# A layer loop written out as straight code, with loads, constants, a second bank and dispatches moved

## The edit

The loop of steps 6 to 13 becomes straight code for every engine, so the step number is a constant everywhere and the extra semaphore increments (`hold`) become plain waits. SyncE issues the small loads first, then x and the attention weights, then the bias rows as soon as VectorE has split them, then the expert weights and the zeros. VectorE makes the constants in step 0, unit 4, not in step 1, unit 0. The buffers t_cos and t_sin are doubled in every step; in step 2 alone, odd chunks of qkv use the bank score[2], and each chunk is issued one turn earlier. The filler matmuls write another bank, and eight of them in step 1 become one. In the last step GpSimd dispatches four of its eight picks ahead of the rms scale and four behind it.

```diff
-            for n in range(FIRST):
+            for n in range(SEQS + 4):
                 iteration(n, n % 2)
-            with eng.Fori(0, (LAST + 1 - FIRST) // 2) as j:
-                for par in range(2):
-                    iteration(j * 2 + (FIRST + par), par)
-            for n in range(LAST + 1, SEQS + 4):
-                iteration(n, n % 2)
+        def chunk_bank(n, c):
+            return score[2] if n == 2 and c % 2 == 1 else side_q
...
-            start_loads(m, sp, ["x_loaded", "small_loaded", "attn_loaded", "moe_loaded"])
-            for j in range(TAIL):
-                row = EXPERTS * REGION + j * P
-                sp.dma_start(m["xs"][row:row + P, :], m["zeros"][:]).then_inc(m["tail_zeroed"], 16)
+            start_loads(m, sp, ["small_loaded", "x_loaded", "attn_loaded"])
             sp.wait_ge(s["part"], 5)
             for k in range(3):
                 sp.dma_start(m["bias3"][k:k + 1, :], part[:, k, :]) \
                     .then_inc(s["bias_in"], 16)
+            start_loads(m, sp, ["moe_loaded"])
+            for j in range(TAIL):
+                row = EXPERTS * REGION + j * P
+                sp.dma_start(m["xs"][row:row + P, :], m["zeros"][:]).then_inc(m["tail_zeroed"], 16)
...
-                after(pe, s["qk_out"], N * CHUNKS + c)
+                dst = chunk_bank(n, c)
+                after(pe, s["qk_out"], N * CHUNKS + c - (1 if n == 2 else 0))
...
-                        keep_clock(8 if n == 1 and u == UNITS - 2 else 1)
+                        keep_clock(1, turned[0] if n < 3 else score[2])
...
+                    if n == 2 and u == 0:
+                        qkv(n, par, 0)
+                    if n == 2 and u % 2 == 0 and u < UNITS - 2:
+                        qkv(n, par, u // 2 + 1)
+                    elif n != 2 and u % 2 == 0:
                         qkv(n, par, u // 2)
...
-                after(v, s["qk_ps"], N * CHUNKS + c)
+                after(v, s["qk_ps"], N * CHUNKS + c - 1)
...
-                hold(v, s["x1"], O + 1, s["held_v"])
+                v.wait_ge(s["x1"], O + 1)
...
-                    if isinstance(n, int) and n == 1 and u == 0:
+                    if n == 0 and u == 4:
                         constants()
...
-                    if u < TPS * TOPK // 2:
+                    if u < (TPS * TOPK // 2 if n < SEQS + 3 else 2):
                         send(n, par, u)
                     for stage in side.get(u, []):
                         stage(n, par)
+                    if n == SEQS + 3 and u == 4:
+                        send(n, par, 2)
+                        send(n, par, 3)
```

More of the change, by code:

```diff
@@ L253, in layers @@
         hn, hT = sb("hn", [P, TPS, D]), sb("hT", [P, TOK])
-        t_cos, t_sin = sb("t_cos", [P, 512]), sb("t_sin", [P, 512])
+        t_cos, t_sin = sb("t_cos", [P, 2, 512]), sb("t_sin", [P, 2, 512])
         qT = sb("qT", [P, 2, PAIRS, TOK])
@@ L283, in layers, with run @@
             "proj_ps xx x2 ss rms2 h2 h2_ps h2T gate_ps glog top w_in wexp wrec idx idxf hot picked rank_ps "
-            "place prod masksum slotf slot x_sum held_v held_p").split()
+            "place prod masksum slotf slot x_sum").split()
         s = {n: ctx.enter_context(nc.semaphore("l_" + n)) for n in names}
         block = ctx.enter_context(nc.Block())
-        FIRST, LAST = 6, SEQS - 3
         def live(k):
-            return not isinstance(k, int) or 0 <= k < SEQS
-        def run(eng, iteration):
-            for n in range(FIRST):
+            return 0 <= k < SEQS
+        def run(iteration):
+            for n in range(SEQS + 4):
                 iteration(n, n % 2)
-            with eng.Fori(0, (LAST + 1 - FIRST) // 2) as j:
-                for par in range(2):
-                    iteration(j * 2 + (FIRST + par), par)
-            for n in range(LAST + 1, SEQS + 4):
-                iteration(n, n % 2)
+        def chunk_bank(n, c):
+            return score[2] if n == 2 and c % 2 == 1 else side_q
         def tile_of(q, t):
@@ L344, in scores @@
                     pe.wait_ge(s["qk_out"], A * CHUNKS + 4)
-                if u == 6:
+                if u == 6 or (u == 2 and A == 0):
                     pe.wait_ge(s["qk_out"], A * CHUNKS + CHUNKS)
@@ L522, in qkv @@
                     pe.wait_ge(s["hT"], N + 1)
-                if isinstance(n, int) and n == 2 and c == 0:
+                if n == 2 and c == 0:
                     pe.wait_ge(m["attn_loaded"], ATTN_LOADS * 16)
@@ L526, in qkv @@
                     pe.wait_ge(s["bias_in"], 3 * 16)
-                after(pe, s["qk_out"], N * CHUNKS + c)
-                bias(side_q[:], part * 512, (part + 1) * 512)
-                mm(side_q[:], hT[:, t * P:(t + 1) * P], m["wqkv"][:, part * 512:(part + 1) * 512],
+                dst = chunk_bank(n, c)
+                after(pe, s["qk_out"], N * CHUNKS + c - (1 if n == 2 else 0))
+                bias(dst[:], part * 512, (part + 1) * 512)
+                mm(dst[:], hT[:, t * P:(t + 1) * P], m["wqkv"][:, part * 512:(part + 1) * 512],
                    start=False, stop=True).then_inc(s["qkv_ps"], 1)
@@ L539, in qk_turn @@
                 for k in range(2 if c < 2 else 4):
-                    ins = tr(side_q[:, k * P:(k + 1) * P], t_cos[:, k * P:(k + 1) * P], ident[:])
+                    ins = tr(chunk_bank(n, c)[:, k * P:(k + 1) * P], t_cos[:, c % 2, k * P:(k + 1) * P], ident[:])
                 ins.then_inc(s["qk_ps"], 1)
@@ L599, in _, with keep_clock @@
                     7: [hidden_grad, gate], 8: [output], 9: [ranks], 10: [gradients], 11: [norm_turn]}
-            def keep_clock(count):
+            def keep_clock(count, bank):
                 for _ in range(count):
-                    mm(score[2][:], m["ones_bf"][:], filler[:], start=True, stop=True)
+                    mm(bank[:], m["ones_bf"][:], filler[:], start=True, stop=True)
             def iteration(n, par):
@@ L608, in iteration @@
                     scores(n, par, u + 2)
-                    if u % 2 == 0:
+                    if n == 2 and u == 0:
[3 more added lines that the diff above has]
+                    elif n != 2 and u % 2 == 0:
                         qkv(n, par, u // 2)
@@ L619, in iteration @@
                     turn_probs(n, par, u)
-                    if isinstance(n, int) and (n < 3 or n == SEQS + 3):
-                        keep_clock(8 if n == 1 and u == UNITS - 2 else 1)
+                    if n < 3 or n == SEQS + 3:
+                        keep_clock(1, turned[0] if n < 3 else score[2])
             pe.wait_ge(s["filled"], 1)
-            keep_clock(8)
+            keep_clock(8, turned[0])
             pe.wait_ge(m["first_loaded"], FIRST_LOADS * 16)
             pe.wait_ge(s["ready"], 4)
-            run(pe, iteration)
+            run(iteration)
         @block.vector
@@ L675, in x_norm @@
                     return
-                if isinstance(n, int) and n in (0, 1):
+                if n in (0, 1):
                     v.wait_ge(s["rs0"], 2 * n + 4)
@@ L749, in output @@
                 V.tensor_tensor(xt, tiles(side_f[:, 0:TOK]), xt, ALU.add).then_inc(s["x1"], 1)
-                hold(v, s["x1"], O + 1, s["held_v"])
+                v.wait_ge(s["x1"], O + 1)
                 for t in range(TPS):
                     V.bn_stats(stats[:, t, :], x[:, tile_of(O, t), :].squeeze(1)).then_inc(s["stat"], 1)
-                hold(v, s["stat"], 4 * O + 2, s["held_v"])
+                v.wait_ge(s["stat"], 4 * O + 2)
                 for t in range(TPS):
@@ L783, in rope @@
                 t, heads = c % 2, (4 if c < 2 else 8)
-                if isinstance(n, int) and n == 2 and c == 0:
+                if n == 2 and c == 0:
                     v.wait_ge(m["attn_loaded"], ATTN_LOADS * 16)
                 v.wait_ge(s["qkv_ps"], N * CHUNKS + c + 1)
-                after(v, s["qk_ps"], N * CHUNKS + c)
-                src = side_q[:, 0:heads * DH].rearrange("p (h a f) -> p h a f", h=heads, a=2)
+                after(v, s["qk_ps"], N * CHUNKS + c - 1)
+                src = chunk_bank(n, c)[:, 0:heads * DH].rearrange("p (h a f) -> p h a f", h=heads, a=2)
                 cos = m["rope"][:, t, 0, :][:, None, None, :].broadcast_to([P, heads, 2, HALF])
                 sin = m["rope"][:, t, 1, :][:, None, :].broadcast_to([P, heads, HALF])
-                dc = t_cos[:, 0:heads * DH].rearrange("p (h a f) -> p h a f", h=heads, a=2)
-                dn = t_sin[:, 0:heads * DH].rearrange("p (h a f) -> p h a f", h=heads, a=2)
+                dc = t_cos[:, c % 2, 0:heads * DH].rearrange("p (h a f) -> p h a f", h=heads, a=2)
+                dn = t_sin[:, c % 2, 0:heads * DH].rearrange("p (h a f) -> p h a f", h=heads, a=2)
                 V.tensor_tensor(dc, src, cos, ALU.mult).then_inc(s["cos"], 1)
@@ L840, in pick @@
                     .then_inc(s["glog"], 1)
-                hold(v, s["glog"], B + 1, s["held_v"])
+                v.wait_ge(s["glog"], B + 1)
                 for t in range(TPS):
@@ L901, in iteration @@
```

(26 more changed lines are left out.)

## The computation

```python
def step(params, x):                      # scanned over the 16 sequences
    z, y = x @ t_k.T, x @ t_v.T
    grads = jax.grad(loss_fn)(params, z, y)
    new_params = params - LR * grads
    return new_params, _recon(new_params, x @ t_q.T)

x = x + attn(layernorm(x))                # the scan above
h = rmsnorm(layernorm(x)); qkv = h @ qkv_w + qkv_b
q, k = rope(q), rope(k)
attn = exp(q @ k.T / 8 - logaddexp(lse, sink))     # window of 128
x1 = layernorm(x) + (attn @ v) @ proj_w + proj_b
h2 = rmsnorm(x1)
topi = top_k(h2 @ gate_w + gate_b, 4)
x = x + x1 + sum over the 4 experts of gw * (silu(g) * u) @ W_down
```

## Where the time went without the edit

| what | value |
|---|---|
| median of 3 runs | 1331.48 us (1330.04 to 1337.93) |
| the profiled execution: its span (its own time is not among the three) | 1334.7 us |
| TensorE busy (PE) | 1096.2 us, 82% |
| VectorE busy (DVE) | 852.9 us, 64% |
| ScalarE busy (ACT) | 629.8 us, 47% |
| GpSimd busy (POOL) | 486.0 us, 36% |
| granted TensorE clock, 60 to 80 us | 0.50 |
| granted TensorE clock, 220 to 340 us | 1.00 |

### Its profile

One profiled execution on the slowest core, in us unless ns is written; L12 is line 12 of the kernel. 1 busy time (PEld: TensorE's weight loads), 2 busy tenths in 40 slices (PEclk: granted clock), 3 DMA queues, 4 the chain that ended last, 5 costly groups with the idle time before them and its releaser, 6 DMA issues. The chain is left out here.

```text
span 1334.7 us, 22974 instructions
## 1 busy us (share of the span) xinstructions
PE 1096.2 (82%) x6360; PEld 733.2 (55%) x6361; DVE 852.9 (64%) x3025; ACT 629.8 (47%) x2211; POOL 486.0 (36%) x644
## 2 busy tenths in 40 slices
PE   6799999999989989998999999998833676676720
PEld 3345666666656656665666666555523665565620
DVE  5238787978869777886978879778731223223307
ACT  1016565565646646564665655656602333333310
POOL 3111214244233323423243243343250565656550
PEclk7659999999999999999999999999966988888765
DMA  7500000000000000000000000000023322323219
GB/s 217 167 0 1 2 1 18 1 18 12 8 18 0 17 1 17 15 3 18 0 17 10 10 18 1 18 18 5 14 65 93 88 78 72 93 80 84 72 40 315
DMA packets 65511, 57.68 MB, mean 43 GB/s; under 512 B 14961, under 2 KB 54802, under 8 KB 65426
## 3 DMA queue, kind: packets, MB, share of 16 engines
q1 hardware_dynamic: 49554, 33.81, 9.3%
q0 software_dynamic: 9216, 19.68, 4.5%
q10 hardware_dynamic: 6656, 3.25, 0.9%
HBM read 30.34 MB, written 26.35 MB: 42 GB/s over the span
## 5 line engine op out<-in xcount | busy, mean ns | idle before, releaser
L1096 POOL TENSOR_TENSOR l_t_cos<-l_t_cos,l_t_sin 128x512 f32<-128x512 f32 (+1 forms) x96 | 104.2, 1085 | 459.6 <-DVE l_t_sin L797 459.6
L961 ACT ACTIVATE l_prob<-l_score,l_nm 128x256 f32<-128x256 f32 (+1 forms) x512 | 213.2, 439 | 3.9 <-DVE l_nm L665 3.7
L1302 POOL DMA_INDIRECT expert_out<-e_yo,e_dest x160 | 153.2, 957 | 141.5 <-ACT e_yo L1428 95.2
L972 ACT COPY l_probT<-l_turned 128x512 f32<-128x512 f32 x192 | 112.9, 588 | 148.8 <-PE l_turned L366 142.2
L658 DVE TENSOR_REDUCE l_mx<-l_score 128x2 f32<-128x512 f32 (+1 forms) x192 | 131.9, 687 | 67.8 <-PE l_score L350 48.3
L366 PE MATMUL l_turned<-ident_sb,l_prob 128*128 128x128 f32 x768 | 123.6, 284 | 29.7 <-DVE l_prob L647 29.1
L94 POOL DMA_INDIRECT expert_rows<-h,slot x128 | 126.6, 989 | 43.1 <-issue 41.3
L647 DVE TENSOR_SCALAR l_prob<-l_prob,l_rec 128x256 f32<-128x256 f32 (+1 forms) x512 | 136.6, 322 | 6.8
L350 PE MATMUL l_score<-l_kpad,l_qT 128*128 128x512 f32 x256 | 134.3, 607 | 0.0
L382 PE MATMUL l_turned<-l_probT,l_vv 128*64 128x128 f32 x1536 | 126.3, 285 | 4.4 <-ACT l_probT L972 2.6
L382 PEld LDWEIGHTS l_turned<-l_probT,l_vv 128*64 128x64 f32 x1536 | 79.9, 136 | 68.1 <-ACT l_probT L972 40.9
(11 more groups left out here) (218 smaller groups left out, 2061.8 us busy)
## 6 DMA issues: line engine op xcount, KB each, us to landing
e_xt<-expert_rows SPq DMA_DIRECT2D x160, 70.0 KB
c_rows<-expert_out SPq DMA_DIRECT2D x16, 512.0 KB, 5.8
wup_sb<-in_wup SPq DMA_DIRECT2D x1, 4096.0 KB, 17.1
expert_rows<-zeros SPq DMA_DIRECT2D x48, 70.0 KB, 2.2
expert_out<-e_yo,e_dest POOLq DMA_INDIRECT x160
expert_rows<-h,slot POOLq DMA_INDIRECT x128
out_x<-c_res ACTq DMA_DIRECT2D x16, 128.0 KB, 5.7
expert_rows<-zeros ACTq DMA_DIRECT2D x16, 70.0 KB
```

The source lines that it names most:

```text
L961: ins = A_.activation(prob[:, b, cols], score[u % 3][:, cols], ACT.Exp, bias=nm[:, b, j:j + 1], scale=0.125, accum_out=sums[:, b, j:j + 1])
L972: A_.copy(probT[:, u % 2, :], turned[u % 2][:]).then_inc(s["probT"], 1)
L1096: g.tensor_tensor(t_cos[:, 0:w], t_cos[:, 0:w], t_sin[:, 0:w], ALU.add).then_inc(s["added"], 1)
L1302: g_.indirect_dma_start(m["ys"], bass.IndirectOffsetOnAxis(ap=dest[:, q, j:j + 1], axis=0), yo[:, q % 2, j, :], None).then_inc(sent[q % 2] ...
```

## A guess before measuring

The order of four in-order engines was taken to set the time, TensorE being fullest. Loop 25, first qkv 2, banks 6 and last-step wait 5 sum to 38 us, from 1331.5 to 1293 us, range 1278 to 1308.

## Measured

The edit saved 2.7% of the run time.

The kernel takes 1298.69 us (1297.67 to 1301.64, four runs) where the kernel before takes 1334.70 us beside it: 0.973 of the time, 95% interval 0.9697 to 0.9764, 36 us less.

What follows compares the result with a forecast made beforehand.

Steps and rivals of the forecast that it cites:

- the feared rival: Written-out steps 6 to 13: each stops twice for code, 5.2 us each, 83 us in all, 1376 us; slower by over 1%: 0.03.
- The term of the loop: Steps 6 to 13: writing eight steps out gives back about 3.1 to 3.4 us each, together 25 us.
- the reference of 54.0 us for a straight step: After the loop: three straight steps up to the final output addition at 872.3 us take 54.0 us each, looped ones 57.4.
- the 5.3 us stop: At the turn of the loop: VectorE stands up to 5.3 us waiting only for its own issue, on the path.
- The first qkv: At the start: it moves little, 2 us earlier, as gains there are mostly offset by x being issued later.
- the wait for the bias rows: Ahead of the first qkv: 7.1 us, queued behind the expert weights and the zeros, goes away.
- the price of loading x behind nine small loads: In the first step: VectorE, already waiting 1.1 us for x, waits some 6 us longer and holds the step.
- the constants: In the first step: they add perhaps 1 us there.
- the seven fillers: Ahead of the first qkv: seven filler matmuls go, about 2 us.
- The two banks: In the six qkv chunks, 7.6 us apart with one bank: about 6 us less, limited by TensorE at half clock.
- The wait for the rms scale in the last step: At the end: VectorE waits 6.8 us behind GpSimd's eight dispatches; moving four behind the scale gives 5 us.

## Afterwards

### Why the prediction came close, and where its terms were off

The forecast was 1293 us, 38 us less; measured are 1298.7 us, 36 us less. The sum was near in part by luck, because terms that missed cancel. Tried one at a time in the kernel before, the loop written out gave 15.6 us and the bias rows moved ahead 10.9 us; taken back one at a time in the changed kernel, the second bank was worth 8.5 us and x behind the small loads had cost 7.2 us. Together that is 27.8 us of the 36 us; the rest fits the increments and the dispatches, which were not measured as cleanly. The trials ran on two chips and in different kernels, so they need not add up.

**The main cause is the loop's turn.** Written out alone, with nothing else changed, the kernel went from 1334.9 to 1319.3 us, 15.6 us, or over two fifths of the whole gain. VectorE stood 5.1 to 5.3 us at each of three turns, waiting for nothing that the profile shows, while packets of code arrived (two, 0.02 MB, in the first stop), and the step with the turn took 60.2 to 60.4 us where the one without took 55.0 to 55.8 us. With one turn in place of three (four steps in the loop's body, not two), 9.2 us came back. The Trainium skill names this ("Runtime: NRT & Kernel Launch", "Instruction fetch mechanics": a taken branch out of the pages at hand stalls for a fetch), and the trace gives the size. Straight code has no such stop (written out, VectorE's longest stop on issue from 230 to 840 us is 0.8 us): the feared rival, in which each written-out step stops twice for code and the time is 1376 us, did not occur.

**The term of the loop was mis-sized: 25 us forecast, 15.6 us measured.** The step that failed is the reference of 54.0 us for a straight step. It was the mean of the last three intervals between additions, 55.1, 54.9 and 52.1 us, and the last of these is short because no new sequence enters in that step. A full straight step took 54.6 to 55.1 us, so a looped step without a turn (55.0 to 55.8 us) cost little more, and the saving lay in three turns, not in eight steps. The eight looped additions also have only seven steps between them, so multiplying their mean excess by eight counted too much. The same prediction had read the 5.3 us stop; three times that number comes close to what was measured.

**The first qkv was forecast 2 us earlier and came 2.1 us later (60.69 to 62.77 us).** That the wait for the bias rows (7.1 us) goes was right; with only these rows moved ahead in the kernel before, on another chip, the first qkv started at 55.4 us and the kernel took 10.9 us less. The step that failed is the price of loading x behind nine small loads: 6 us were added for VectorE's wait, and it grew by 8.0 us (1.1 to 9.1 us); the next step's output addition came 10.7 us later (45.4 to 56.1 us). The rest, the constants at +1 us less 2 us for the seven fillers, was forecast at -1 us and came to about +1 us: before, TensorE was ready for the first qkv at 53.6 us, where its wait began, and so it was ready 9.2 us later. Which of the two was off is not shown. With x put first again and all else kept, the first qkv started at 56.4 us and the kernel took 1291.5 us, 7.2 us less than the change. This part of the change costs time.

**The two banks were forecast at 6 us "limited by TensorE at half clock"; taking them away cost 8.5 us (1298.7 to 1307.2 us), and the premise was wrong.** In the changed kernel the granted clock in that step rose from 0.50 (1.2 GHz) to 1.00 (2.4 GHz) at about 68.5 us, after TensorE had worked on two chunks back to back, and stayed. With one bank it was 0.50 to 0.74 on average over stretches of 5 to 10 us from 65 to 100 us: it came up at about 75 us and fell again at about 82 us, beside a wait of 1.5 us for GpSimd, where the changed kernel has none over 0.62 us from the second chunk on. In a kernel with one bank where only the bias rows came earlier, a chunk took 5.3 to 5.6 us while the clock was 1.00 and 8.5 to 9.0 us once it had fallen. So the banks probably pay chiefly by keeping the clock. They do not always keep it: in the changed kernel with the extra semaphore increments put back it fell to 0.50 from 87 to 94 us. The Trainium skill ("TensorE: Matmul & The Clock Gate", "HAM oscillation — how this bites in real kernels") tells of waits that put the clock back so that the next stretch starts slow; in the profile of before the clock was 1.00 as the 7.1 us wait began, fell to 0.50 within it and stayed there for over 20 us, which agrees. How long it stays is not fixed by the wait: with the loop alone written out, a wait of 6.2 us at the same place was followed by 1.00 from about 65 us to 79 us.

**The wait for the rms scale in the last step was forecast to give 5 us.** It fell from 6.8 to 1.8 us as forecast, and the stretch from the last addition to the last slots from 116.4 to 109.9 us. With the loop alone written out that stretch stayed at 116.5 us. On another chip, one profile each, it took 116.4 us in the changed kernel with the increments put back and 121.2 us in the kernel before with only the bias rows moved; both have the increments, so these 4.8 us point to the moved dispatches, as forecast. They were not tried alone.

**Not in the sum at all:** the extra semaphore increments. Putting them back brought two waits of 0.15 us per step back to VectorE and doubled its wait for the scale of the first norm (5.3 to 10.6 us over the run). The time rose by about half a per cent, to an interval (0.9753 to 0.9803 of before) that overlaps that of the change, so some 6 us are likely and not proven; the fall of the clock in that run's profile, some 3 us, may be part of them.

### What to carry to other kernels

Price a hardware loop by its turns: find the step that is longer than its neighbours, and count how often it turns; a longer body turns less often but can make another engine stop. When a reference step is taken from a trace, leave out steps that do less work. Ahead of a slow stretch of TensorE look at the clock first, for a second independent piece of work behind a wait may be worth more by holding the clock than by overlap; and before loads are reordered, ask which engine waits first for the one that is moved back.

### What was not expected of the hardware

- The turn's price depends on the engine and the body: with two steps in the body VectorE stopped 5.1 to 5.3 us and TensorE not at all for its own issue; with four, TensorE stopped 3.3 us as well and the turn took about 7 us.
- A semaphore increment as an instruction of its own behind a wait showed up as 0.15 us of VectorE's idle time, 31 times 0.15 us in the run (2.4 and 2.4 us).
- Kernels with the same first steps differ there: the first score product came 38.0 us after the first qkv in the profile of before and 33.4 us in the two kernels with only the loop changed, and the clock explains it (0.50 for nearly all of it in one, 0.91 to 1.00 for some 15 us in the others). A stage read from a single profile can thus differ by some 4 us for no change made in it; whether this varies from run to run or from kernel to kernel, one profile of each does not show.
